# Half-chunk PSUM slots in a mixture-of-experts stage, and a denser feeder in the attention stage

### What does this kernel compute?

```python
xn = layernorm(x)
# attention on xn
q, k, v = xn @ Wq + bq, xn @ Wk + bk, xn @ Wv + bv
ctx = softmax(q @ k.T / 8) @ v                # per head
a = layernorm(xn + ctx @ Wo + bo, eps=1e-3) * gamma + beta
# experts on xn: every expert is computed for every token
w = top2(softmax(xn @ gate_w)), normalized
gate, up = split(xn @ gate_up_w[e])           # each N x 2048
out[e] = (silu(gate) * up) @ down_w[e]        # N x 1024
f = sum over the top 2 experts of w[e] * out[e]
return x + a + f
```

### What was edited?

It has three parts. In the expert stage, a chunk is computed in two halves of 512 tokens; each half has its own two banks of `psA` (gate and up), its own SiLU and multiply over 128x512, and the matmuls of a half wait only for the same half of the chunk before. The order of the matmuls stays the same. In the attention stage, two K projections are made by one feeder unit, both into `psT`, with one wait for the two evictions (8 units become 4). And the feeder puts its units into the first 7 tenths of a round's groups, where it had spread them over all.

```diff
--- before.py
+++ after.py
@@ -442,29 +442,34 @@
                 units.append(u_tr(kt, 0))
                 units.append(u_tr(kt, 1))
 
-            def u_k(hk):
-                def f(hk=hk):
-                    g = hk % 2
+            def u_k(p):
+                def f(p=p):
                     W("tensor", "tV", psT_free[0])
                     tt = None
-                    for dch in range(DC):
-                        rhs = xnkb[:].rearrange(
-                            "p (e k c n) -> p c e k n", e=2, k=2, c=DC)[:, dch, par]
-                        tt = I("tensor", lambda E, d=dch, hk=hk, g=g, r=rhs: E.matmul(
-                            psT[:, g * 256:g * 256 + 256],
-                            wkb[:, d * D + hk * 128:d * D + hk * 128 + 128],
-                            r, start=(d == 0), stop=(d == DC - 1)),
-                            "tT" if dch == DC - 1 else None)
+                    for g in range(2):
+                        hk = 2 * p + g
+                        for dch in range(DC):
+                            rhs = xnkb[:].rearrange(
+                                "p (e k c n) -> p c e k n", e=2, k=2, c=DC)[:, dch, par]
+                            tt = I("tensor", lambda E, d=dch, hk=hk, g=g, r=rhs: E.matmul(
+                                psT[:, g * 256:g * 256 + 256],
+                                wkb[:, d * D + hk * 128:d * D + hk * 128 + 128],
+                                r, start=(g == 0 and d == 0),
+                                stop=(g == 1 and d == DC - 1)),
+                                "tT" if (g == 1 and dch == DC - 1) else None)
                     W("vector", "tT", tt)
-                    ev = I("vector", lambda E, hk=hk, g=g: E.tensor_scalar(
-                        out=ktb[:, par * 2048 + hk * 256:par * 2048 + hk * 256 + 256],
-                        in0=psT[:, g * 256:g * 256 + 256],
-                        scalar1=bkr[:, hk:hk + 1], scalar2=None, op0=ALU.add), "tV")
+                    ev = None
+                    for g in range(2):
+                        hk = 2 * p + g
+                        ev = I("vector", lambda E, hk=hk, g=g: E.tensor_scalar(
+                            out=ktb[:, par * 2048 + hk * 256:par * 2048 + hk * 256 + 256],
+                            in0=psT[:, g * 256:g * 256 + 256],
+                            scalar1=bkr[:, hk:hk + 1], scalar2=None, op0=ALU.add), "tV")
                     psT_free[0] = ev
                 return f
 
-            for hk in range(DC):
-                units.append(u_k(hk))
+            for p in range(4):
+                units.append(u_k(p))
 
             def u_v(kt, half):
                 def f(kt=kt, half=half):
@@ -620,7 +625,8 @@
                         prev_ctx_evac_l[0] = emit_ctx_evac(pqt, pv, sup == 0)
                 pending = (gidx, qt, sc, hf)
                 gidx += 1
-                want = (gli + 1) * len(feeder) // len(groups)
+                eff = max(1, (len(groups) * 7) // 10)
+                want = min(len(feeder), (gli + 1) * len(feeder) // eff)
                 while fpos < want:
                     feeder[fpos]()
                     fpos += 1
@@ -743,6 +749,7 @@
         TBW = min(512, TOKTH)
         gu_mm_done = {}
         hid_done = {}
+        hid_half = {}
         comb_done = {}
         comb_mm_last = None
         first_dw = True
@@ -787,43 +794,53 @@
                     if (th, e, fc) == (0, 0, 0):
                         W("tensor", "tS", p15_tS)
                         W("tensor", "tV", p15_tV)
-                    key_ps = (th, e, fc - 1)
+                    key_ps = (th, e, fc - 1, 0)
                     if fc == 0:
                         if e > 0:
-                            key_ps = (th, e - 1, FC - 1)
+                            key_ps = (th, e - 1, FC - 1, 0)
                         elif th > 0:
-                            key_ps = (th - 1, EXPERTS - 1, FC - 1)
+                            key_ps = (th - 1, EXPERTS - 1, FC - 1, 0)
                         else:
                             key_ps = None
-                    if key_ps is not None:
-                        W("tensor", "tS", hid_done[key_ps][0])
-                        W("tensor", "tV", hid_done[key_ps][1])
-                    mm = None
+                    if key_ps is not None and key_ps in hid_half:
+                        W("tensor", "tS", hid_half[key_ps][0])
+                        W("tensor", "tV", hid_half[key_ps][1])
+                    sl_mm = sl_silu = sl_mul = None
                     for nb in range(NB):
-                        for dch in range(DC):
-                            I("tensor", lambda E, d=dch, nb=nb, th=th, buf=buf: E.matmul(
-                                psA[:, nb * TBW:(nb + 1) * TBW],
-                                wgbuf[:, buf * D + d * 128:buf * D + d * 128 + 128],
-                                xntf[:, d * Q + th * TOKTH + nb * TBW:
-                                     d * Q + th * TOKTH + nb * TBW + TBW],
-                                start=(d == 0), stop=(d == DC - 1)))
-                        for dch in range(DC):
-                            mm = I("tensor", lambda E, d=dch, nb=nb, th=th, buf=buf: E.matmul(
-                                psA[:, 1024 + nb * TBW:1024 + (nb + 1) * TBW],
-                                wubuf[:, buf * D + d * 128:buf * D + d * 128 + 128],
-                                xntf[:, d * Q + th * TOKTH + nb * TBW:
-                                     d * Q + th * TOKTH + nb * TBW + TBW],
-                                start=(d == 0), stop=(d == DC - 1)),
-                                "tT" if (nb == NB - 1 and dch == DC - 1) else None)
-                    gu_mm_done[(th, e, fc)] = mm
-                    W("scalar", "tT", mm)
-                    s = I("scalar", lambda E: E.activation(
-                        silb[:, 0:TOKTH], psA[:, 0:TOKTH], AF.Silu), "tS")
-                    W("vector", "tS", s)
-                    v = I("vector", lambda E, fc=fc: E.tensor_mul(
-                        hidb[:, fc * TOKTH:(fc + 1) * TOKTH],
-                        silb[:, 0:TOKTH], psA[:, 1024:1024 + TOKTH]), "tV")
-                    hid_done[(th, e, fc)] = (s, v)
+                        u = fc * NB + nb
+                        sl = u % 2
+                        kp2 = (th, e, fc - 1, 1)
+                        if nb == 1 and fc == 0:
+                            kp2 = (th, e - 1, FC - 1, 1) if e > 0 else (
+                                (th - 1, EXPERTS - 1, FC - 1, 1) if th > 0 else None)
+                        if nb == 1 and kp2 is not None and kp2 in hid_half:
+                            W("tensor", "tS", hid_half[kp2][0])
+                            W("tensor", "tV", hid_half[kp2][1])
+                        mm = None
+                        for gu in range(2):
+                            wb = wgbuf if gu == 0 else wubuf
+                            for dch in range(DC):
+                                mm = I("tensor", lambda E, d=dch, nb=nb, th=th, buf=buf,
+                                       sl=sl, gu=gu, w=wb: E.matmul(
+                                    psA[:, sl * 1024 + gu * 512:sl * 1024 + gu * 512 + TBW],
+                                    w[:, buf * D + d * 128:buf * D + d * 128 + 128],
+                                    xntf[:, d * Q + th * TOKTH + nb * TBW:
+                                         d * Q + th * TOKTH + nb * TBW + TBW],
+                                    start=(d == 0), stop=(d == DC - 1)),
+                                    "tT" if (gu == 1 and dch == DC - 1) else None)
+                        W("scalar", "tT", mm)
+                        sl_silu = I("scalar", lambda E, sl=sl: E.activation(
+                            silb[:, sl * 512:sl * 512 + TBW],
+                            psA[:, sl * 1024:sl * 1024 + TBW], AF.Silu), "tS")
+                        W("vector", "tS", sl_silu)
+                        sl_mul = I("vector", lambda E, fc=fc, nb=nb, sl=sl: E.tensor_mul(
+                            hidb[:, fc * TOKTH + nb * TBW:fc * TOKTH + nb * TBW + TBW],
+                            silb[:, sl * 512:sl * 512 + TBW],
+                            psA[:, sl * 1024 + 512:sl * 1024 + 512 + TBW]), "tV")
+                        hid_half[(th, e, fc, nb)] = (sl_silu, sl_mul)
+                        sl_mm = mm
+                    gu_mm_done[(th, e, fc)] = sl_mm
+                    hid_done[(th, e, fc)] = (sl_silu, sl_mul)
                 if first_dw:
                     first_dw = False
                 else:
```

### What did one profiled run look like?

One profiled execution on the slowest core, in us unless ns is written; L12 is line 12 of the kernel. 1 busy time (PEld: TensorE's weight loads), 2 busy tenths in 40 slices (PEclk: granted clock), 3 DMA queues, 4 the chain that ended last, 5 costly groups with the idle time before them and its releaser, 6 DMA issues.

```text
span 7835.5 us, 120909 instructions; the slowest of 8 cores (7788.0 to 7835.5 us)
## 1 busy us (share of the span) xinstructions
PE 5595.6 (71%) x49824; PEld 3050.2 (39%) x49824; DVE 1994.1 (25%) x3652; ACT 2547.3 (33%) x2546; POOL 57.3 (1%) x112
## 2 busy tenths in 40 slices
PE   2666766676667666777633777888887778888887
PEld 1344444444444444444411333333333333333333
DVE  3333333333333333333265111111111111111111
ACT  0366666666666666666500000000000000000000
POOL 0000000000000000000000000000000000000000
PEclk8667767776777677767666999999999999999999
DMA  4033223223221322122211111111112211111112
GB/s 86 22 76 74 52 66 76 68 51 73 76 66 50 76 74 68 50 76 66 74 43 67 65 65 59 40 57 59 59 59 83 79 65 50 47 59 59 57 59 73
DMA packets 125777, 495.43 MB, mean 63 GB/s; under 512 B 13888, under 2 KB 13888, under 8 KB 98112
## 3 DMA queue, kind: packets, MB, share of 16 engines
q1 hardware_dynamic: 87552, 243.31, 9.2%
q0 software_dynamic: 15104, 110.17, 8.4%
q10 hardware_dynamic: 22592, 134.23, 4.4%
HBM read 479.31 MB, written 117.44 MB: 76 GB/s over the span
## 4 chain that ended last, share of the span: by engine, by line
PE 60%; ACT 14%; DVE 12%; DMA 7%; issue 6%; ACTq 1%; DVEq 0%; POOL 0%; POOLq 0%; SPq 0%
PE psA L804 13%; PE psB L851 11%; PE psA L811 11%; ACT ptb L523 10%; PE psB L543 8%; PE psA L509 5%; DVE ctxa L564 4%; DVE hidb L823 4%; PE psT L453 4%; ACT silb L820 3%; PE psT L474 3%; DMA pstg<-gate_up 2%; DMA pstg<-down 2%; DMA wsc<-pstg 2%; PE psA L692 1%
## 5 line engine op out<-in xcount | busy, mean ns | idle before, releaser
L523 ACT ACTIVATE ptb<-psA,constv 128x1024 bf16<-128x1024 f32 x2048 | 2230.7, 1115 | 1363.9 <-PE psA L509 1054.9
L543 PE MATMUL psB<-vxb,ptb 128*128 128x65 bf16 x16384 | 1076.9, 220 | 1072.5 <-ACT ptb L523 729.0
L804 PE MATMUL psA<-xntf,wgbuf 128*128 128x512 bf16 x4096 | 1096.7, 416 | 664.5 <-DVE hidb L823 644.3
L543 PEld LDWEIGHTS psB<-vxb,ptb 128*128 128x128 bf16 x16384 | 816.3, 114 | 1433.9 <-issue 1400.5
L820 ACT ACTIVATE silb<-psA 128x1024 f32<-128x1024 f32 x256 | 262.4, 1025 | 3192.0 <-PE psA L811 3119.1
L509 PE MATMUL psA<-qtb,ktb 64*128 64x128 bf16 x16384 | 1041.3, 265 | 1.3 <-DVE vxb L483 0.9
L564 DVE TENSOR_TENSOR ctxa<-ctxa,psB 128x455 f32<-128x455 f32 x1488 | 677.7, 511 | 1398.2 <-PE psB L543 1389.4
L811 PE MATMUL psA<-xntf,wubuf 128*128 128x512 bf16 x4096 | 969.3, 379 | 0.0
L851 PE MATMUL psB<-dwb,hidb 128*128 128x512 bf16 x4096 | 896.5, 382 | 43.0 <-DVE hidb L823 43.0
L804 PEld LDWEIGHTS psA<-xntf,wgbuf 128*128 128x128 bf16 x4096 | 410.2, 104 | 1283.6 <-issue 916.1
L823 DVE TENSOR_TENSOR hidb<-silb,psA 128x1024 bf16<-128x1024 f32 x256 | 312.7, 1222 | 2306.6 <-ACT silb L820 2280.3
(11 more groups left out here) (78 smaller groups left out, 1318.4 us busy)
## 6 DMA issues: line engine op xcount, KB each, us to landing
wsc<-pstg ACTq DMA_DIRECT2D x96, 1024.0 KB, 5.5
pstg<-gate_up POOLq DMA_DIRECT2D x64, 1024.0 KB, 10.7
wgbuf<-wsc SPq DMA_DIRECT2D x256, 256.0 KB, 2.8
wubuf<-wsc SPq DMA_DIRECT2D x256, 256.0 KB, 3.0
dwb<-wsc SPq DMA_DIRECT2D x16, 4096.0 KB, 15.1
xst<-x_batch SPq DMA_DIRECT2D x64, 512.0 KB, 3.5
pstg<-down POOLq DMA_DIRECT2D x32, 1024.0 KB, 10.4
xst<-x_own SPq DMA_DIRECT2D x16, 512.0 KB, 3.7
```

Source lines behind the costliest of these rows:

```text
L523: e = I("scalar", lambda E, sl=slot: E.activation(ptb[:, sl * 1024:(sl + 1) * 1024], psA[:, sl * 1024:(sl + 1) * 1024], AF.Exp, bias=const ...
L543: sc=sc, par=par: E.matmul(psB[:, co:co + 65], ptb[:, sl * 1024 + pc:sl * 1024 + pc + 128], vxb[:, (par * 2 + sc) * H * 65 + h * 65: (par ...
L804: I("tensor", lambda E, d=dch, nb=nb, th=th, buf=buf: E.matmul(psA[:, nb * TBW:(nb + 1) * TBW], wgbuf[:, buf * D + d * 128:buf * D + d * 1 ...
```

### What were the times without the change?

| | |
|---|---|
| time, median of 3 executions | 8370.85 us (7830.73 to 8383.49) |
| time of the profiled execution | 7837.09 us |
| its span (slowest core, core 7) | 7835.5 us |
| TensorE matmul busy | 5595.6 us (71%) |
| ScalarE busy | 2547.3 us (33%) |
| VectorE busy | 1994.1 us (25%) |
| mean granted TensorE clock, core 7 | 0.820 |
| chain that ended last | TensorE 60%, ScalarE 14%, VectorE 12%, DMA 7%, issue 6% |

### Did it help?

Faster: a run takes 9.4% less time than it did.

The change took 9% off: the ratio of the times is 0.906, with a 95% interval of 0.891 to 0.921. Its two fastest executions took 7115.8 and 7115.9 us, and the fastest of the kernel before 7819.4 us.

The account below looks back on a forecast made before the run. The prediction took TensorE's gaps after each of 256 expert chunks to lie on the path that sets the end. 7837 - 810 (expert stage) + 60 (attention stage) = 7087, say 7100 us, range 7020 to 7600.

Parts of the forecast that it names:

- the gaps also cost clock: Expert stage: gate/up stretches with gaps run at a granted clock of 0.93, down-projection stretches without gaps at 1.00.
- The gain of the expert stage: Expert stage: 860 us saved on chunks less 50 us at down-projection starts, a gain of 810 us.
- the saving per chunk: Expert stage: 32 matmuls take 6.90 us without gaps instead of 10.26; 3.36 us times 256 is 860 us.
- the start of the 16 down-projections: Expert stage: a wait remains for the last half's multiply and the down weights, 3 us times 16, 50 us.
- a new wait, for the down weights: Down-projection starts: weights issued two chunks ahead need 15.1 us, two chunks now last 13.8 us; within the 3 us wait.
- The attention stage was to lose 60 us: Attention stage: less cover for the precast stall plus a longer tail at low clock, 60 us lost.
- ScalarE's waits for the weight precast: Attention stage: store of 3.90 us then load of 10.54 us are less covered, about 1 us in each of 32 rounds.
- a longer tail of light work at a low clock: Attention stage: the rest of the 60 us lost, given no size of its own in the prediction.
- The way to the other side: Expert stage: continuous matmuls draw the clock to 0.72, 3680 us against 3520, kernel 8050 us; chance of slower 0.02.

Follow-up runs that it names:

- the expert part alone: The kernel before with the half-chunk slots of the expert stage and nothing of the attention part; its two executions took 7449.5 and 7473.8 us.

### Why was the prediction right, and what was off in it?

The main cause of the measured outcome is the overlap in the expert stage. Before, each of 256 chunks ended with TensorE idle for some 2.6 us, while ScalarE and VectorE worked off the chunk that filled all of `psA`. With two slots of half a chunk, that work runs beside the other half's matmuls: TensorE's idle time in the stage went from 687 to 59 us on core 7, and the stage from 3521 to 2745 us. With the same half-chunk operations, but a chunk's matmuls made to wait for the second half's SiLU and multiply of the chunk before, so that only the first half's stayed covered, the gap was 1.62 us and the stage took 3143 us, half of the gain gone. The finer operations save nothing by themselves: those of two halves take 2.6 us, those of a whole chunk took 2.25 us. The Trainium skill, "Perfetto Trace Analysis", section "Optimizing Tensor Performance", has this as its advice: let independent matmul groups go through different PSUM banks, so that the evacuation of one overlaps the matmuls of the next. The runs agree: covering the last 1.62 us of each of 256 gaps is worth 398 us.

The prediction held that the gaps also cost clock, and this step was right. On the same core TensorE's busy time for the same 12288 matmuls fell from 2834 to 2673 us, 161 us, as the granted clock rose from 0.95 to 0.99. In the chain of waits of the kernel before, core 7, one sees where the clock had gone (start us, us, what); these are the SiLU and the multiply of a gap, the eight gate matmuls behind it, then eight up and eight gate matmuls:

```profile
5714.92 1.03 ACT silb L820
...
5716.05 1.23 DVE hidb L823
...
5717.42 3.39 PE psA L804 x8
5720.81 1.73 PE psA L811 x8
5722.54 1.73 PE psA L804 x8
```

The eight matmuls behind the gap take 3.39 us, the first 2.5 us of it at a granted clock of 0.50, which is the level of 1.2 GHz; the next eight take 1.73 us, at 1.00, the level of 2.4 GHz. Some chunks pay this and some don't (1.89 us behind the gaps next to this one), and this is how 628 us of idle time became 789 us of loss, 3.1 us a chunk.

The gain of the expert stage was 810 us forecast and 776 us measured (789 us on core 7). The term that was mis-sized is the saving per chunk, forecast as 10.26 less 6.90 us, 3.36 us times 256. The 10.26 us were read off one 50 us window with 156 matmuls. The whole stage of core 7 gives less: 3521 us, less 883 us for 4096 down matmuls at 0.2155 us, less the 22 us wait where the second half of the tokens begins and the 43 us at the starts of the down-projections, is 2573 us, or 10.05 us a chunk. After the change the same working, with 2732 us and waits of 21 and 38 us, gives 6.99 us. The saving was 3.06 us a chunk, so this term was 77 us too large. On the other side, 50 us were charged for the start of the 16 down-projections as if nothing had been there before; before had 43 us of such waits, and after has 38 us, so this term was 55 us too large as a cost. The two misses nearly cancel, and that is luck.

The prediction foresaw a new wait, for the down weights, and it came. The load of 4096 KB is issued when the gate/up matmuls of two chunks ahead are done, and two chunks last about 14 us where they had lasted about 20. On core 2, chain of waits after:

```profile
5444.43 0.43 SPq L790
...
5444.95 15.10 DMA dwb<-wsc
5460.05 0.35 issue
5460.40 1.51 PE psB L868 x4
...
5462.14 11.77 PE psB L868 x49
5473.91 0.05 issue
```

The wait is 2.5 us on average on core 7 (32.5 us in 13 waits) and 2.7 us on core 2 (43.5 us in 16), near the 3 us forecast. It can cost clock too, which was not in the forecast: here the first four matmuls took 1.51 us at a granted clock of 0.63, and the next 49 took 11.77 us at 0.91, where a run of 49 at 1.00 takes 10.74 us.

The attention stage was to lose 60 us, 32 us of it in ScalarE's waits for the weight precast (three units a round that load a piece of the expert weights and store it again, from ScalarE's queue), and the rest by a longer tail of light work at a low clock. It lost 64 us (3551 to 3615 us). That the squeezed feeder leaves less work beside the precast load was the right mechanism, and the larger part: with norm, K and V units paired and squeezed and only the precast units put back to where they had been, the stage took 3558 us against 3622 us, and 47 of these 64 us are waits for the load. With the pairing alone, and nothing squeezed, it took 3546 us. The reason is in the rounding of the positions: before, a round's first and third precast unit were 4 groups apart (60 and 64), after the change 3 (41 and 44). The third unit's load can start only when the first one's store has landed, so this distance is all that covers 3.9 us of store and 9 to 10.5 us of load. Between the kernels before and after, the waits for the load grew by 28 us, 0.9 us a round where the sum had 1 us. But the place of the precast units costs more than that, 2.0 us a round, 1.5 us of it in these waits: the pairing by itself shortens them by 28 us, and what else it does takes the gain away again. The other term, some 28 us for the longer tail at a low clock, is the step that doesn't hold up. The clock did fall, from 0.72 to 0.66, but with the precast units back it stayed at 0.66, and the stage was 7 us longer than before, 13 us if the waits for the load are left out. Most of the fall (0.72 to 0.68) comes with the pairing alone, without any longer tail. Outside the waits the stage did get 29 us longer (3289 to 3318 us), but 17 us of that went away with the precast units put back; what the 13 us left are stays open.

The way to the other side, that matmuls without a pause draw the clock down so far that the stage gets slower, did not come about: core 7 had 0.99 over 2732 us. Even at 0.85, which one core had with the expert part alone, the stage took 3150 us, less than the 3521 us of before. That 7116 us came so near the 7100 us forecast is in part luck: in each stage the terms missed by more than their sums, and rounding the sum of 7087 us up brought it 13 us nearer.

### What carries over to other kernels?

Where an engine fills all the banks, hands over, and waits, splitting the tile so that half is worked off while the other half is filled can gain nearly the whole gap. Gap length times count, read from the group's idle column, was four fifths of the gain here (628 of 789 us); the busy column at a clock under 1.00 says how much may come on top (161 us). Take a per-chunk time from the whole stage divided by its chunks, not from one window. When work is moved to other places in a queue, look for the transfers that this work was hiding: here one group less between two units cost 2.0 us a round, and shortening a chunk from 10 to 7 us uncovered a 15 us load issued two chunks ahead.

### What did the runs show of the hardware?

A gap's price in clock is not proportional to its length. Gaps of about 2.6 us in every 10 us (the kernel before) left the granted clock at 0.95, and TensorE's busy time in the expert stage was 161 us longer than with next to no gaps; gaps of 1.62 us in every 8.5 us (the chunk made to wait for the second half's work) left it at 0.99, and the busy time was 27 us longer.

A granted clock of 0.81 is seen too, which is neither the level of 1.2 GHz nor that of 2.4 GHz. Core 5 after the change, two stretches of the expert stage with TensorE busy throughout; the columns are the stretch, its length, busy time and number of instructions of PE, PEld, DVE, ACT and POOL, the granted clock, the DMA share and GB/s:

```profile
6200.00:6250.00 50.00, 50.00 (x233) 22.63 (x232) 10.27 (x14) 2.66 (x5) 0.00 (x0) 1.00 0.07 22
...
6400.00:6450.00 50.00, 50.00 (x192) 20.75 (x191) 8.81 (x12) 1.79 (x3) 0.00 (x0) 0.81 0.03 11
```

The same 50 us hold 233 matmuls at 1.00 and 192 at 0.81. The Trainium skill, "TensorE: Matmul & The Clock Gate", Part 1, tells of a peak-current limiter that takes a die to 13/16 of the clock soon after three of its cores run dense matmuls, and holds it there while the load lasts. The level agrees with the 0.81. That three busy cores are enough does not: the four cores of die 0 ran the whole expert stage after the change at 0.98 to 0.99, with TensorE busy for 97 to 98% of it. When the level is granted to some cores and not to others, no run here shows.
